# Binary convolution block on one core: padded bf16 rows of 36 instead of 34 columns with the pad column left out of the products, images 0 to 2 signed from the group sum, and four more seed copies on VectorE

### What does this kernel compute?

```python
def _pad(x): return jnp.pad(x, ((0, 0), (0, 0), (0, 1), (1, 1)))

def _L0_conv_ref(x, w1, gamma1, beta1, mean1, var1, w2, gamma2, beta2, mean2, var2):
    out = _pad(x)
    out = _conv(bsign(out), bsign(w1))
    out = jax.nn.relu(_bn(out, gamma1, beta1, mean1, var1))
    out = _pad(out)
    out = _conv(bsign(out), bsign(w2))
    out = _bn(out, gamma2, beta2, mean2, var2) + x
    return jax.nn.relu(out)

def _gn(v, G=32, eps=1e-05):
    g = v.reshape(B_, G, C_ // G, H_, W_)
    m = jnp.mean(g, axis=(2, 3, 4), keepdims=True)
    s = jnp.var(g, axis=(2, 3, 4), keepdims=True)
    return ((g - m) / jnp.sqrt(s + eps)).reshape(v.shape)

x = x + _L0_conv_ref(_gn(x), ...)
```

### What was edited?

- The planes get two columns of pad on each side in place of one, so an image row of 32 bf16 begins at an even element, and rows are 36 elements apart. The differences lose their pad and hold 32 elements a row in place of 34.
- The tap on the middle column runs first on all 32 columns. The left and right taps of layer 0 and of all `own` products run on the 31 columns for which they don't read a pad, so 496 columns in place of 512. The `shared` products of layer 1, whose pad isn't zero, keep 512.
- Images 0, 1 and 2 each get a fold of three steps in place of five, with no square of the mean. ScalarE signs them with the group sum as bias and -4 as scale, so the sign is reversed, and the threshold has scale -1 for them. GpSimd's step between is left out for them. Image 3 gets a chain of its own, whose fold takes the squares of images 0 to 3 together.
- GpSimd fills the pads of layer 1 after the threshold's parameters and no longer ahead of them. VectorE no longer clears the side pads of layer 0.
- The seed copy in layer 1 of images 11, 15, 19 and 23 goes from ScalarE to VectorE.

```diff
@@ -38,14 +38,18 @@
     PIX = H * W
     HR = H // 2
     HALF = HR * W
-    WP = W + 2
+    C0 = 2
+    WP = W + 2 * C0
+    KEPT = ((1, 0, W), (0, 1, W), (2, 0, W - 1))
     EROWS = HR + 1
     NB = B // BATCH
     AHEAD = 6
-    CHAINS = ((0, 1), (1, 2), (2, 4), (4, 6), (6, 8))
-
-    LAST_CHAIN = (2, 4)
+    CHAINS = ((0, 1), (1, 2), (2, 3), (3, 4), (4, 6), (6, 8))
+
+    LAST_CHAIN = (3, 5)
+    DIRECT = 3
     PLAIN = 0
+    SEED = 3
     SEEDS = (B - 7, B - 3)
     WARM = 4
     TAIL = 4
@@ -73,7 +77,7 @@
         w_sum = sb("w_sum", [P, L, KW, P], BF16)
 
         planes = [sb(f"planes{l}", [P, SLOTS[l], EROWS + HR, WP], BF16) for l in range(L)]
-        diffs = [sb(f"diffs{l}", [P, DIFFS[l], 2, HR, WP], BF16) for l in range(L)]
+        diffs = [sb(f"diffs{l}", [P, DIFFS[l], 2, HR, W], BF16) for l in range(L)]
         u = sb("u", [P, RING, PIX], F32)
         warm = sb("warm", [P, HALF], BF16)
         ones = sb("ones", [P, 1], BF16)
...
@@ -144,29 +150,30 @@
         x_added = [sem(f"x_added{j}") for j in range(RING)]
         stored = sem("stored")
 
-        CLEARS = 3
+        CLEARS = 2
         FOLD = 5
+        SUM_FOLD = 3
         SCAL = 9
         ADDS = 4
         HALVES = 2
 
         block = ctx.enter_context(nc.Block())
 
+        def chain_folds(k):
+
+            return SUM_FOLD * min(k, DIRECT) + FOLD * max(k - DIRECT, 0)
+
         def folds(b):
 
-            return FOLD * (LAST_CHAIN[b] if b < len(LAST_CHAIN) else b + len(CHAINS) - len(LAST_CHAIN))
+            return chain_folds(LAST_CHAIN[b] if b < len(LAST_CHAIN) else b + len(CHAINS) - len(LAST_CHAIN))
 
         def scals(b):
 
-            return SCAL * b + (LAST_CHAIN[b] - b if b < len(LAST_CHAIN) else len(CHAINS) - len(LAST_CHAIN))
-
-        def chain_scals(k):
-
-            return k + (SCAL - 1) * sum(last < k for last in LAST_CHAIN)
-
-        def chain_of(i):
-
-            return [i < c1 for _, c1 in CHAINS].index(True)
+            return SCAL * b + (1 if b > 0 else 0)
+
+        def mean_scals(i):
+
+            return SCAL + 1 if BATCH <= i < CHAINS[4][1] else scals(i // BATCH) + 1
 
         def plain(l, i):
 
@@ -175,6 +182,14 @@
         def paired(l, i):
 
             return sum(not plain(l, n) for n in range(i + 1))
+
+        def by_vector(i):
+
+            return i in range(*SEEDS) or (i % BATCH == SEED and 2 * BATCH <= i < SEEDS[0])
+
+        def vector_seeds(i):
+
+            return sum(by_vector(n) for n in range(i + 1))
 
         def by_dma(i):
 
...
@@ -277,10 +295,12 @@
 
                 if not has(i):
                     return
-                if i < len(LAST_CHAIN) * BATCH:
-                    act.wait_ge(scal_step, chain_scals(chain_of(i)) + 1)
-                else:
-                    act.wait_ge(scal_step, scals(i // BATCH) + 1)
+                if i < DIRECT:
+                    act.wait_ge(fold_step, chain_folds(i + 1))
+                    nc.scalar.activation(even_odd(planes[0][:, i % BATCH]), by_parity(image(i)), ACT.Sign,
+                                         bias=first_sum[:, i, i:i + 1], scale=-float(GROUP)).then_inc(planes_ready[0], 1)
+                    return
+                act.wait_ge(scal_step, mean_scals(i))
                 if i >= SLOTS[0]:
                     act.wait_ge(conv_done[0], i - SLOTS[0] + 1)
                 nc.scalar.activation(even_odd(planes[0][:, i % BATCH]), by_parity(image(i)), ACT.Sign,
@@ -294,12 +314,11 @@
                 act.wait_ge(conv_done[0], i + 1)
                 if i == 0:
                     act.wait_ge(threshold_ready, 1)
-                    act.wait_ge(pads_ready, 2)
                 if i >= 2:
                     act.wait_ge(shared_done[1], i - 1)
                     act.wait_ge(diffs_ready[1], i - 1)
                 nc.scalar.activation(even_odd(planes[1][:, q]), acc[0][:, q].rearrange("p e (r c) -> p e r c", c=W),
-                                     ACT.Sign, bias=th_bias[:]).then_inc(planes_ready[1], 1)
+                                     ACT.Sign, bias=th_bias[:], scale=-1.0 if i < DIRECT else 1.0).then_inc(planes_ready[1], 1)
 
             def seed(l, i):
 
@@ -307,7 +326,7 @@
                     return
                 if plain(l, i):
                     return
-                if l == 1 and i in range(*SEEDS):
+                if l == 1 and by_vector(i):
                     return
                 sums = bank(l, i)
                 act.wait_ge(shared_done[l], paired(l, i))
@@ -343,8 +362,7 @@
         def _(dve):
             nc.vector.memset(warm[:], 0.0).then_inc(warm_set, 1)
             nc.vector.memset(stat[:], 0.0).then_inc(cleared, 1)
-            nc.vector.memset(planes[0][:, :, :, 0:WP:WP - 1], 0.0).then_inc(cleared, 1)
-            nc.vector.memset(planes[0][:, :, HR, 1:1 + W], 0.0).then_inc(cleared, 1)
+            nc.vector.memset(planes[0][:, :, HR, C0:C0 + W], 0.0).then_inc(cleared, 1)
             dve.wait_ge(cleared, CLEARS)
 
             def moments(h, i):
@@ -370,8 +388,10 @@
 
             def fold(n, i, base, gstat_read, c0=0, c1=BATCH):
 
-                if n == 0:
+                if n == 0 or (n == 2 and i < DIRECT):
                     dve.wait_ge(aggr_done, i + 1)
+                elif i < DIRECT:
+                    dve.wait_ge(fold_step, base + n - 2)
                 else:
                     dve.wait_ge(fold_step, base + n)
                 if n == 0:
@@ -386,7 +406,7 @@
                 else:
                     if gstat_read > 0:
                         dve.wait_ge(scal_step, gstat_read)
-                    ins = nc.vector.transpose(gstat[:], gsum[:].rearrange("p (g o) -> p g o", o=1).to_broadcast([P, SQ // GROUP, GROUP]))
+                    ins = nc.vector.transpose(first_sum[:, i] if i < DIRECT else gstat[:], gsum[:].rearrange("p (g o) -> p g o", o=1).to_broadcast([P, SQ // GROUP, GROUP]))
                 ins.then_inc(fold_step, 1)
 
             def differences(l, i):
@@ -396,13 +416,15 @@
                 if plain(l, i):
                     return
                 q = i % DIFFS[l]
+                if l == 1 and i == 0:
+                    dve.wait_ge(pads_ready, 2)
                 dve.wait_ge(planes_ready[l], i + 1)
                 if i >= DIFFS[l]:
                     dve.wait_ge(conv_done[l], i - DIFFS[l] + 1)
                 flat = planes[l][:, i % SLOTS[l]].rearrange("p r c -> p (r c)")
-                even = bass.AP(flat.tensor, flat.offset, [list(flat.ap[0]), [WP, 2], [1, HR * WP]])
-                odd = bass.AP(flat.tensor, flat.offset + EROWS * WP, [list(flat.ap[0]), [0, 2], [1, HR * WP]])
-                nc.vector.tensor_tensor(diffs[l][:, q].rearrange("p e r c -> p e (r c)"), even, odd, ALU.subtract).then_inc(diffs_ready[l], 1)
+                even = bass.AP(flat.tensor, flat.offset + C0, [list(flat.ap[0]), [WP, 2], [WP, HR], [1, W]])
+                odd = bass.AP(flat.tensor, flat.offset + EROWS * WP + C0, [list(flat.ap[0]), [0, 2], [WP, HR], [1, W]])
+                nc.vector.tensor_tensor(diffs[l][:, q], even, odd, ALU.subtract).then_inc(diffs_ready[l], 1)
 
             def residual(i):
 
@@ -423,7 +445,7 @@
 
                 sums = bank(1, i)
                 dve.wait_ge(shared_done[1], i + 1)
-                nc.vector.tensor_copy(sums[:, 1, :], sums[:, 0, :]).then_inc(seeded[1], 1)
+                nc.vector.tensor_copy(sums[:, 1, :], sums[:, 0, :]).then_inc(vector_seeded, 1)
 
             def sum_taps(l):
 
@@ -446,9 +468,11 @@
             def early_fold(k, n):
 
                 c0, c1 = CHAINS[k]
+                if k == DIRECT:
+                    c0 = 0
                 first = c0 // BATCH * BATCH
-                read = 2 if k - 1 in LAST_CHAIN else 1
-                fold(n, c1 - 1, FOLD * k, chain_scals(k - 1) + read if k else 0, c0 - first, c1 - first)
+                read = (0, 0, 0, 0, 2, SCAL + 1)[k]
+                fold(n, c1 - 1, chain_folds(k), read, c0 - first, c1 - first)
 
             def early_aggregate(i):
                 aggregate(i)
@@ -458,21 +482,23 @@
                 if t == 0:
                     early_moments(0)
                     early_aggregate(0)
-                    for n in range(FOLD):
+                    for n in range(2, FOLD):
                         early_fold(0, n)
                     early_moments(1)
                     early_aggregate(1)
-                    for n in range(FOLD):
+                    for n in range(2, FOLD):
                         early_fold(1, n)
                     early_moments(2)
                     for i in range(BATCH):
                         differences(0, i)
                 elif t == 1:
                     early_aggregate(2)
+                    for n in range(2, FOLD):
+                        early_fold(2, n)
                     early_moments(3)
                     early_aggregate(3)
                     for n in range(FOLD):
-                        early_fold(2, n)
+                        early_fold(3, n)
                         if n % 2:
```

(60 more changed lines are left out.)

### What does the profiler show before the change?

How to read it: one execution, slowest core, us unless ns; L and a number is a source line. 1 busy time by engine, 2 the same in 40 slices (tenths; PEclk the granted TensorE clock), 3 DMA queues, 4 the chain that set the end, 5 groups by cost and what they waited for, 6 DMA issues and landing times.

```text
span 154.1 us, 2332 instructions
## 1 busy us (share of the span) xinstructions
PE 141.3 (92%) x625; PEld 60.6 (39%) x625; DVE 135.9 (88%) x285; ACT 133.3 (87%) x152; POOL 93.9 (61%) x192
## 2 busy tenths in 40 slices
PE   6958899999999999999999999999999999999700
PEld 2323344434444444444444444444444434444200
DVE  2599999999999999999899998999898788884890
ACT  3257866899999999999999999999999999979850
POOL 1773721645388927782788458873778379938730
PEclk9999999999999999999999999999999999999995
DMA  5999999989999999989494856749392918595997
GB/s 149 336 417 413 294 388 390 383 314 391 283 420 328 357 367 328 291 320 265 186 235 178 186 222 119 289 85 321 72 306 74 296 81 203 210 266 210 249 346 291
DMA packets 12396, 41.83 MB, mean 272 GB/s; under 512 B 1504, under 2 KB 1504, under 8 KB 12384
## 3 DMA queue, kind: packets, MB, share of 16 engines
q1 hardware_dynamic: 10224, 34.35, 58.0%
q0 software_dynamic: 2016, 7.34, 24.8%
q10 hardware_dynamic: 144, 0.00, 0.1%
HBM read 17.57 MB, written 16.78 MB: 223 GB/s over the span
## 4 chain that ended last, share of the span: by engine, by line
PE 75%; DVE 13%; DMA 4%; issue 2%; ACT 1%; SPq 1%; DVEq 0%; POOL 0%; POOLq 0%
PE acc L756 43%; PE acc L738 21%; PE acc L717 10%; DVE bn L360 5%; DMA xs<-x 4%; DVE u L417 3%; DVE xs L440 2%; DVE diffs L405 1%; ACT planes L286 1%; ACT planes L301 1%; DVE stat L369 1%; DVEq L63 0%; DVE mean_sq L378 0%; DVE gstat L389 0%; DVE statT L383 0%
## 5 line engine op out<-in xcount | busy, mean ns | idle before, releaser
L756 PE MATMUL acc<-diffs,w_sign 128*128 128x512 bf16 x324 | 79.9, 383 | 0.1
L653 POOL TENSOR_TENSOR xs<-xs,u 128x256 f32<-128x256 f32 x62 | 44.4, 747 | 25.3 <-DVE diffs L405 12.5
L756 PEld LDWEIGHTS acc<-diffs,w_sign 128*128 128x128 bf16 x324 | 31.0, 97 | 41.4 <-issue 3.9
L405 DVE TENSOR_TENSOR diffs<-planes 128x1088 bf16<-128x1088 bf16 x54 | 38.9, 719 | 8.1 <-ACT planes L301 8.1
L417 DVE SCALAR_TENSOR_TENSOR u<-acc,y_scale,xs 128x512 f32<-128x512 f32 x64 | 44.7, 742 | 0.8 <-PE acc L756 0.5
L360 DVE BATCH_NORM_STATS2 bn<-xs 128x6 f32<-128x512 f32 x64 | 41.9, 664 | 2.9 <-DMA xs<-x 2.9
L738 PE MATMUL acc<-planes,w_sum 128*128 128x512 bf16 x162 | 44.5, 383 | 0.0
L286 ACT ACTIVATE planes<-xs,neg_mean 128x1024 bf16<-128x1024 f32 x32 | 36.9, 1152 | 6.3 <-POOL neg_mean L576 5.3
L328 ACT ACTIVATE u<-u,z_bias,rstd 128x1024 f32<-128x1024 f32 x31 | 38.4, 1240 | 0.7 <-DVE u L417 0.6
L301 ACT ACTIVATE planes<-acc,th_bias 128x1024 bf16<-128x1024 f32 x32 | 35.5, 1109 | 1.8 <-PE acc L717 1.5
L314 ACT COPY acc<-acc 128x512 f32<-128x512 f32 x50 | 29.5, 589 | 4.1 <-PE acc L738 4.1
(11 more groups left out here) (60 smaller groups left out, 43.2 us busy)
## 6 DMA issues: line engine op xcount, KB each, us to landing
xs<-x SPq DMA_DIRECT2D x31, 512.0 KB, 6.0
out<-xs SPq DMA_DIRECT2D x28, 512.0 KB, 3.2
xs<-u POOLq DMA_DIRECT2D x14, 512.0 KB, 4.6
out<-xs SPq DMA_DIRECT2D x8, 256.0 KB, 2.8
w_raw<-w SPq DMA_DIRECT2D x2, 384.0 KB, 7.6
xs<-x SPq DMA_DIRECT2D x2, 256.0 KB, 3.0
prm_sb<-prm ACTq DMA_DIRECT2D x1, 4.0 KB, 2.9
```

Source lines behind the costliest of these rows:

```text
L405: nc.vector.tensor_tensor(diffs[l][:, q].rearrange("p e r c -> p e (r c)"), even, odd, ALU.subtract).then_inc(diffs_ready[l], 1)
L653: nc.gpsimd.tensor_tensor(xi, xi, u[:, i % RING, half(h, ADDS)], ALU.add).then_inc(out_ready, 1)
L756: ins = nc.tensor.matmul(sums[:, e, :], w_sign[:, l, e * KW + k, :], diffs[l][:, q, e, :, k:k + W], start=False, stop=(k == KW - 1), skip_ ...
```

### How fast was the old version?

| | |
|---|---|
| time, median of 3 | 155.84 us (155.51 to 155.92) |
| profiled execution | 156.04 us |
| its span | 154.1 us |
| mean granted clock | 0.988 |
| PE busy | 141.3 us, 92%, 625 matmuls |
| DVE busy | 135.9 us, 88% |
| ACT busy | 133.3 us, 87% |
| POOL busy | 93.9 us, 61% |
| chain that ended last | PE 75%, DVE 13%, DMA 4%, issue 2% |

### What happened to the run time?

Faster: a run takes 1.2% less time than it did.

The changed kernel takes 153.67 us (median of 4 runs, 153.61 to 154.09) against 155.88 us before (4 runs, 155.51 to 156.09): a ratio of 0.988, with a 95% interval of 0.984 to 0.992. That is 2.2 us less. The profiled execution took 153.7 us and its span is 151.8 us, 2.3 us shorter than the span before.

A forecast was written before the change was run, and what follows sets the result against it. The prediction took TensorE to bound the kernel nearly throughout from about 31 to 144 us, with ScalarE and VectorE almost as full. Savings of 2.3 + 0.6 - 0.3 = 2.6 us gave 153.2 us, range 151.8 to 155.0 us.

The forecast's parts named there:

- the columns: TensorE's matmuls: 340 of them lose 16 of 512 columns at 0.22 us each, saving 2.3 us.
- the start: Image 2 signed near 14.16 us, once image 0's threshold ends, instead of 14.91 us: 0.75 us gained, 0.6 us counted.
- nearly full up to 31 us: VectorE has little room up to 31 us, so of the 0.75 us gained early only 0.6 us was counted.
- ScalarE and the seeds: A shorter TensorE alone would soon wait for ScalarE and VectorE; four copies of 589 ns go to VectorE at 690 ns.
- held back 0.3 us: ScalarE gets no relief before image 11, for which 0.3 us was given back from the savings.
- VectorE's differences: VectorE's 54 differences shrink from 1088 to 1024 elements, by 6% of 719 ns at most, some 2 us in all.
- strongest rival: Gapped 32-element rows cost VectorE 0.18 us more per difference, 9.7 us over 54; about 157.5 us; slower had chance 0.10.

### Why the prediction's total held, though two of its steps failed

The prediction gave 153.2 us (151.8 to 155.0), with faster at 0.85; measured were 153.67 us, 2.2 us less. The direction and the size were met, but the size by luck: the two savings that were counted, 2.3 us for the columns and 0.6 us for the start, are each worth nothing by themselves, and two that were not counted stand in their place, the even row starts of the middle taps and waits for ScalarE that went away.

**The main cause.** The middle taps of the 2x3 filter got cheaper, because their rows now begin at even elements. For rows of 30 to 32 bf16 elements the time of a matmul followed the number of four-byte words that its rows touch, and not its columns. Before, every middle tap read rows of 32 elements from an odd element, 17 words in place of 16, and took 229 ns against 216 ns. There are 606/3 = 202 such matmuls, and the change puts them all on even elements: 202 x 13.3 ns = 2.7 us less. In exchange the right taps now start at odd elements, and so would the left taps if they weren't cut. Where the side taps are cut to 31 columns they touch 16 words and stay at 216 to 217 ns. In the 32 groups of layer 1 with summed weights (`shared`) they are not cut, and 64 of them take 229 to 230 ns: 0.85 us more. The net is 1.84 us of TensorE's work. A run of 24 matmuls for each row pattern showed the price by itself: 216 ns for 32 wide from an even element, 229 ns for 32 wide odd, 216 ns for 31 wide at either start, 203 ns for 30 wide even.

**Where the 2.3 us of span lie.** Not all of the 1.84 us reaches the end, since VectorE sets the pace up to some 31 us. From the 121st of the 625 matmuls to the start of the last, the kernel before took 111.76 us and the changed one 109.97 us: 1.79 us. In that part 168 matmuls took some 229 ns before and 56 after, 112 x 13.3 ns = 1.5 us. Six waits of 0.74 us together became one of 0.24 us, 0.5 us. Some 0.2 us is given back, because the other matmuls take about 0.4 ns more each than before. The other 0.5 us of span lie ahead of it. The first matmul of image 0 began at 8.89 us in place of 9.26 us, as the weights had landed earlier. In the seven traces of full kernels it began between 8.08 and 9.26 us, so these 0.37 us are no gain of the change. The remaining 0.17 us came between there and the 121st matmul. 29 further executions of the kernel before had a median of 155.60 us, by which the gain is 1.9 us.

**The columns, the step that failed.** The prediction counted 340 matmuls x 16/512 x 0.22 us = 2.3 us. With the columns cut alone, on the old rows, the kernel took 155.87 us against 155.60 us (ratio 1.002, interval 0.999 to 1.004): the cut gives nothing, and a row of 31 indeed touches 16 words from either start, as many as one of 32 from an even one. What the cut does is to keep the price of the new row starts away. With the whole change but no cut, rows 36 apart throughout, the kernel took 156.88 us, 1.2 us more than before. Neither half is worth anything alone. The clue stood in the kernel before: groups of six matmuls took 1.32 us, which is 220 ns each as a mean, and hid 216, 229, 216 ns. The mean of a mixed group was taken for the price of a column.

The Trainium skill's page "TensorE: Matmul & The Clock Gate", section "Wait — 56ns, not 53.3ns?", gives 215.7 ns from start to start for 512 columns at 2.4 GHz. The traces agree for rows from even elements (215 to 217 ns) and for unbroken runs (216 to 218 ns), and differ for broken rows of 32 from odd elements (229 ns); there the measurement decides.

**The start, the second step that failed.** Signing images 0 to 2 from the group sum, with a chain for image 2 alone, was counted at 0.6 us. TensorE did begin image 2 at 14.89 us in place of 16.12 us, 1.2 us earlier, of which 0.4 us is the earlier landing of the weights. As forecast, ScalarE then signed image 2 as soon as it had thresholded image 0. But the kernel with the old start and all the rest of the change took 153.63 us: the start is worth nothing measurable. Counted from the first matmul of image 0, both kernels stand at 31 us in the same place, to 0.01 us. VectorE is busy 47.7 of the 48.4 us from 9.2 to 57.6 us, and reached the scaled sums of the second image only at 28.5 us, with moments of images 8, 9 and 10 between them and the sums of the first. TensorE needed that bank empty, as the timeline of the changed kernel shows (the arrow names what ended the idle time before the matmuls):

```profile
29.99 0.83 PE L766 MATMUL acc<-planes,w_sum 128*128 128x512 bf16 x3 [0.56 <-DVE u L439]
31.09 1.25 PE L787 MATMUL acc<-diffs,w_sign 128*128 128x512 bf16 x5 [0.27 <-DVE diffs L427]
```

At 31.09 us the lead of 1.2 us over the kernel before (31.59 us) had shrunk to 0.5 us. The prediction named VectorE as nearly full up to 31 us, and gave only 0.15 us back for it; it should have given back all.

**ScalarE and the seeds, a step that held but had no term.** The prediction said that a shorter TensorE alone would soon wait for its full neighbours, and it took four copies of 589 ns (the seeds) off ScalarE without giving that a price. With the four seeds back on ScalarE the kernel took 154.81 us, 1.1 us more, because ScalarE's copy ended just before the products that needed it, once in four images. From the 121st matmul on that kernel had six waits of 1.3 us together, the changed one a single wait of 0.24 us. The kernel before had the same wait, 0.10 us in four images (1.42 us for a group that else takes 1.32 us). Against the kernel before, the waits fell by 0.5 us, which the sum had no term for. The one wait that stayed, 0.24 us, comes before image 11, where the prediction had held back 0.3 us.

**VectorE's differences, right.** The prediction had them 6% shorter at most. They fell by 38 ns each (5%), 2.1 us in all, and did not slow on broken rows, so its strongest rival (0.18 us more each, 157.5 us) did not come. In the kernel without the cut they were as short, 682 ns, and it still was slower than before: the shorter differences do not make the gain. The Trainium skill's page "VectorE: DVE Perf Modes", section "Mode 2×_1P — pack two bf16 into one 32-bit read", asks for 16-bit types, unit step and four-byte alignment for two results a cycle. With the clock of 0.96 GHz that its table "Specifications" gives, an estimate from the page is 0.52 ns an element. The 64 elements saved 38 ns, which is 0.59 ns each and near to that.

### What carries over to other kernels?

Where a bf16 operand is read in rows of some 30 elements, price a matmul by the four-byte words that its rows touch, not by its columns (rows of 24 cost more than that here). Give the rows an even start and an even distance, and cut a shifted tap by one element so that it does not touch another word. An unbroken run of 512 pays next to nothing for an odd start (217 against 216 ns). Where the mean of a group of alike matmuls is a few ns above the fastest, look at single ones by access pattern before taking the mean as a rate. A head start was worth nothing here ahead of a stretch in which another engine is full. Shorter work on the busiest engine can uncover a wait for another one: here it lost 1.1 us where that other engine wasn't relieved.

### What did the runs show that was not expected?

- A matmul of 496 columns in 16 rows of 31 elements takes the 216 ns of one of 512 columns; 480 columns take 203 ns from an even element and 216 ns from an odd one.
- The same 512 elements cost 229 ns as 16 broken rows and 217 ns as one run, both from an odd element.
- Sums written with a gap of one after each 31 columns cost 217 ns in place of 216 ns.
- Rows of 24 cost 177 ns (even) and 185 ns (odd), more than their words account for (162 and 176 ns). The reason stays open.
